# A routed two-layer kernel: sixteen first-stage pieces, expert weights loaded earlier, and the last tiles taken by ScalarE

### What is the reference?

```python
h = gelu(einsum('bnd,hd->bnh', x, fc1_w) + fc1_b)            # 128 -> 512
shared = einsum('bnh,sh->bns', h, fc2_w) + fc2_b              # 96 outputs for all
expert_x = einsum('bnh,bph->bnp', h, experts_w[indices]) + experts_b[indices]   # 32 by sequence
y = concatenate([shared, expert_x], -1)

scores = y @ router_w.T                                       # 8 experts
top_v, top_i = top_k(scores, 2)
w = softmax(top_v)
for e in range(8):
    out += gelu(y @ w1[e].T) @ w2[e].T * (weight of e in w)   # 128 -> 512 -> 128
return x + out
```

### What was edited?

Stage one now has sixteen pieces of two sequences. In PE's program rank(p-2) stands between the two halves of up(p), so two pieces behind. DVE's order for piece p is y_first(p-1), place_pairs(p-2), expert_low(p-3), choose and mark of p-1; the first list is counted at piece 11 and written at piece 12. There are four buffers of down weights (`CB`) and eight of rows (`YB`), each half as large. The bias products stand behind up(0) and behind down(1). SP loads the weights of the first three tiles before it waits for any scatter. Behind stage one, DVE does the counts of the second list and place_pairs of the last piece ahead of the first tile_low.

In the tail ACT evicts the tiles from 20 on (`BY_ACT`), DVE counts the finished tiles up to 19 and PE those behind, and SP issues the stores. DVE sums as soon as tile 19 has landed.

```diff
-PIECES = (2, 2) + (4,) * (CHUNKS - 1)
-NP = len(PIECES)
+PER = 2
+NP = SEQS // PER
-LIST_PIECE = (5, 7, LAST)
+LIST_PIECE = (LAST - 6, LAST - 2, LAST)
-XB, YB, WB, PB, RB = 3, 4, 4, 5, 3
+XB, CB, YB, WB, PB, RB = 3, 4, 8, 4, 5, 3
+BY_ACT = TILES - 3
...
             def load_cexp(p, experts):
-                wait(sp, a_down, p - 1)
+                wait(sp, a_down, p - CB + 1)
...
+            for p in range(2, NP, 2):
+                experts = registers(itok_row[0:1, p * PER:(p + 2) * PER], 0, CEXP - 1)
+                load_cexp(p, experts[0:PER])
+                if p <= EXP:
+                    load_expert(p - 2)
+                    load_expert(p - 1)
+                load_cexp(p + 1, experts[PER:])
...
+                if p == NP - 2:
+                    sp.wait_ge(s_list, 1)
+                    sp.wait_ge(s_wlo, EXP)
+                    sp.sem_inc(s_go, 1)
+                    listed(0, LIST_WIDE[0])
+                    for t in range(LIST_WIDE[0]):
+                        load_weights(t)
...
                 for t in range(LIST_START[n], LIST_START[n + 1]):
-                    if (t - LIST_START[n]) % 4 == 0:
+                    if n and (t - LIST_START[n]) % 4 == 0:
                         listed(t, min(t + 4, LIST_START[n + 1]))
                     pick(t)
-                    if t == 0:
-                        sp.wait_ge(s_wlo, EXP)
-                    load_weights(t)
+                    if n:
+                        load_weights(t)
...
+            for c in range(CHUNKS):
+                sp.wait_ge(s_fin, c + 1)
+                sp.dma_start(by_token(out)[:, c, :], z[:, c, 0, :]).then_inc(s_out, 16)
...
         def _(act):
...
-            def tile_done(t):
-                act.wait_ge(s_zout[t % RB], 16 * scattered(t))
-                act.sem_inc(s_done, 1)
+            def flat(t):
+                act.wait_ge(c_down, t + 1)
+                act.wait_ge(c_rows, t)
+                width = blocks(t) * P
+                act.activation(yT[:, 0:width], results_of[t % 2][:, 0:width], ACT.Copy).then_inc(c_flat, 1)
+
+            def rows_of(t):
+                act.wait_ge(c_turn, t + 1)
+                act.wait_ge(s_zout[t % RB], 16 * scattered(t - RB))
+                for r in range(blocks(t)):
+                    ins = act.activation(rows[:, t % RB, r, :], tr[:, r, :], ACT.Copy, scale=rows_in(t)[:, r, P + 1:P + 2])
+                ins.then_inc(c_rows, 1)
...
-                if t >= 5:
-                    tile_done(t - 5)
-            for t in range(TILES - 5, TILES):
-                tile_done(t)
-            for c in range(CHUNKS):
-                act.wait_ge(s_fin, c + 1)
-                act.dma_start(by_token(out)[:, c, :], z[:, c, 0, :]).then_inc(s_out, 16)
+                if t - 2 >= BY_ACT:
+                    flat(t - 2)
+                    rows_of(t - 2)
+            for t in range(TILES - 2, TILES):
+                flat(t)
+                rows_of(t)
...
         def _(dve):
...
+            def tile_done(t):
+                dve.wait_ge(s_zout[t % RB], 16 * scattered(t))
+                dve.sem_inc(s_done, 1)
+
             def rows_of(t):
                 dve.wait_ge(c_turn, t + 1)
                 if t >= RB:
-                    dve.wait_ge(s_zout[t % RB], 16 * scattered(t - RB))
+                    tile_done(t - RB)
...
             for p in range(NP):
+                if p:
+                    y_first(p - 1)
                 if p >= 2:
                     place_pairs(p - 2)
-                if p:
-                    y_first(p - 1)
-                if p >= 2 and p - 2 == LIST_PIECE[0]:
-                    early_counts(0)
-                    early_list(0)
+                if 3 <= p < EXP + 3:
+                    expert_low(p - 3)
                 if p:
                     choose(p - 1)
                     mark(p - 1)
-                    expert_low(p - 1)
+                if p == LIST_PIECE[0] + 2:
+                    early_counts(0)
+                if p == LIST_PIECE[0] + 3:
+                    early_list(0)
...
             place_pairs(LAST - 1)
-            early_counts(1)
-            picked_low(1)
-            tile_low(0, 0)
             choose(LAST)
             mark(LAST)
+            early_counts(1)
+            place_pairs(LAST)
+            dve.tensor_copy(end_i[:, :], run[:, NP, :]).then_inc(s_end, 1)
+            picked_low(1)
             early_list(1)
+            tile_low(0, 0)
             tile_low(0, 1)
             picked_low(2)
-            place_pairs(LAST)
-            dve.tensor_copy(end_i[:, :], run[:, NP, :]).then_inc(s_end, 1)
             tile_low(1, 0)
-            for t in range(2, TILES):
+            for t in range(2, BY_ACT + 2):
...
-            flat(TILES - 2)
-            rows_of(TILES - 2)
-            flat(TILES - 1)
-            rows_of(TILES - 1)
-
+            for t in range(BY_ACT - RB, BY_ACT):
+                tile_done(t)
...
         def _(pe):
...
-            keep_clock(9)
-            spread_bias(0)
+            keep_clock(8)
             for p in range(NP):
-                up(p)
+                up(p, 0, 2)
+                if p >= 2:
+                    rank(p - 2)
+                up(p, 2, FB)
                 if p == 0:
-                    spread_bias(1)
+                    spread_bias(0)
...
-                down(p, 1, PIECES[p])
-                if p:
-                    rank(p - 1)
+                down(p, 1)
+                if p == 1:
+                    spread_bias(1)
+                    pe.wait_ge(a_bias, 1)
 
             turn_in(0)
+            rank(LAST - 1)
             turn_y(LAST)
+            score(LAST)
             tile_up(0, 0)
+            rank(LAST)
             turn_in(1)
-            score(LAST)
             tile_up(0, 1)
...
+            for t in range(BY_ACT, TILES):
+                pe.wait_ge(s_zout[t % RB], 16 * scattered(t))
+                if t == BY_ACT:
+                    pe.wait_ge(s_done, BY_ACT)
+                pe.sem_inc(s_done, 1)
```

213 lines of the change are left out of this document (105 added, 108 removed).

### What did one profiled run look like?

How to read it: one execution, slowest core, us unless ns; L and a number is a source line. 1 busy time by engine, 2 the same in 40 slices (tenths; PEclk the granted TensorE clock), 3 DMA queues, 4 the chain that set the end, 5 groups by cost and what they waited for, 6 DMA issues and landing times.

```text
span 241.1 us, 3554 instructions
## 1 busy us (share of the span) xinstructions
PE 212.0 (88%) x1107; PEld 168.3 (70%) x1107; DVE 149.9 (62%) x458; ACT 125.8 (52%) x178; POOL 165.4 (69%) x172
## 2 busy tenths in 40 slices
PE   7999999999996269989999999999999999998200
PEld 2768678668766248868888888888888888887100
DVE  3454275366756057869999999986666652213593
ACT  2566745744753026856677666666777623241000
POOL 6306527777777777587878778877887777776710
PEclk9999999999999555999999999999999999999955
DMA  6665546563711695099948966666699918414968
GB/s 171 195 208 169 132 160 198 134 197 123 230 59 45 210 372 234 25 367 366 357 165 284 384 254 238 235 224 230 236 329 371 360 58 263 184 50 137 361 228 325
DMA packets 25860, 53.45 MB, mean 222 GB/s; under 512 B 4936, under 2 KB 11344, under 8 KB 23794
## 3 DMA queue, kind: packets, MB, share of 16 engines
q1 hardware_dynamic: 19648, 42.55, 51.6%
q0 software_dynamic: 4544, 8.54, 10.2%
q10 hardware_dynamic: 1650, 2.16, 2.5%
HBM read 24.34 MB, written 13.02 MB: 155 GB/s over the span
## 4 chain that ended last, share of the span: by engine, by line
POOL 44%; issue 23%; PE 13%; DVE 8%; DMA 7%; ACT 2%; SPq 1%; POOLq 0%; ACTq 0%; DVEq 0%
POOL results L442 28%; POOL slots L435 16%; PE hp L852 4%; PE dd L863 3%; DMA w<-ffn 3%; DMA results<-rows,back_row 2%; PE hp L908 2%; DVE z L832 2%; DVE z L830 2%; PE tr L877 1%; DMA slots<-y_rows,slot 1%; DMA cexp_bias<-in_cexp_b 1%; ACT hs_raw L501 1%; PE misc L841 0%; DVE ffn L725 0%
## 5 line engine op out<-in xcount | busy, mean ns | idle before, releaser
L442 POOL DMA_INDIRECT results<-rows,back_row x78 | 93.0, 1193 | 24.8 <-issue 23.5
L435 POOL DMA_INDIRECT slots<-y_rows,slot x64 | 66.6, 1041 | 37.5 <-DVE slot L632 19.2
L908 PE MATMUL hp<-xs,w 128*128 128x512 f32 x192 | 52.7, 413 | 2.1 <-DMA w<-ffn 2.1
L501 ACT ACTIVATE hs_raw<-hp 128x1024 f32<-128x1024 f32 x32 | 32.8, 1026 | 33.2 <-PE hp L908 33.2
L908 PEld LDWEIGHTS hp<-xs,w 128*128 128x128 f32 x192 | 38.2, 200 | 11.2 <-issue 2.5
L739 DVE TENSOR_TENSOR hs<-hs_raw,hs 128x1024 fp32r<-128x1024 f32 x32 | 39.0, 1219 | 2.8 <-ACT hs L509 2.4
L509 ACT ACTIVATE hs<-hs_raw 128x1024 fp32r<-128x1024 f32 x32 | 33.9, 1061 | 0.5
L467 ACT ACTIVATE hs_raw<-hp,fc_bias 128x512 f32<-128x512 f32 (+1 forms) x36 | 22.8, 640 | 20.3 <-PE hp L852 20.3
L863 PE MATMUL dd<-cond,hs_raw 128*128 128x128 f32 x256 | 32.3, 278 | 0.0
L863 PEld LDWEIGHTS dd<-cond,hs_raw 128*128 128x128 f32 x256 | 30.0, 192 | 0.8 <-issue 0.8
L852 PE MATMUL hp<-xs_raw,fc 128*128 128x512 f32 (+1 forms) x72 | 29.6, 555 | 0.0
(11 more groups left out here) (142 smaller groups left out, 263.6 us busy)
## 6 DMA issues: line engine op xcount, KB each, us to landing
w<-ffn SPq DMA_DIRECT2D x16, 1024.0 KB, 5.5
picked<-slots SPq DMA_DIRECT2D x16, 264.0 KB, 2.8
ffn_raw<-in_wT SPq DMA_DIRECT2D x8, 512.0 KB, 4.7
z<-results SPq DMA_DIRECT2D x8, 512.0 KB, 7.2
narrow_w<-in_wT SPq DMA_DIRECT2D x7, 512.0 KB, 7.5
cond<-in_cexpT SPq DMA_DIRECT2D x32, 64.0 KB, 2.0
x_rows<-in_x SPq DMA_DIRECT2D x1, 2048.0 KB, 10.4
out<-z ACTq DMA_DIRECT2D x8, 256.0 KB, 2.9
```

Source lines behind the costliest of these rows:

```text
L435: pool.indirect_dma_start(out=slots, out_offset=bass.IndirectOffsetOnAxis(ap=slot[:, p, n:n + 1], axis=0), in_=y_rows[:, p % YB, k, r, :], ...
L442: pool.indirect_dma_start(out=results, out_offset=bass.IndirectOffsetOnAxis(ap=back_row[:, t, r:r + 1], axis=0), in_=rows[:, t % RB, r, :] ...
L501: act.activation(hs_raw[:, (NP + t) % 2, 1, g, :], hp[:, g, :], ACT.Gelu).then_inc(c_gelu, 1)
L908: mm = pe.matmul(hp[:, g, n * TILE:(n + 1) * TILE], w[:, t % WB, 0, part, f * P:(f + 1) * P], xs[:, (NP + t) % XB, v, :], start=m == 0, st ...
```

### How long did it take before?

| what | us |
|---|---|
| three timed executions | 244.56, 248.92, 246.32 |
| their median | 246.32 |
| the profiled execution, its own time | 242.82 |
| its span, first to last instruction | 241.10 |
| busy in the span: PE, DVE, ACT, POOL | 212.0, 149.9, 125.8, 165.4 |

### What was predicted before the run?

Bound: POOL's scatters up to the 56th, then PE from turn_in(3). Terms -1.4-5.9+1.7 = -5.6, then -0.9 and -0.5, sum -7.0: 242.82 to 235.8 profiled, plus 3.5 for the median 239.3; range 234 to 246.

### What happened to the run time?

New time over old: 0.966, so faster.

The changed kernel takes 236.95 us (median of four runs, 236.16 to 237.38); the kernel before took 245.50 beside it (244.56 to 248.92). The ratio is 0.966, 95% interval 0.960 to 0.972: faster, by more than the measurement can miss. One execution of the kernel before, 248.92, ran in a slower state, and ratios leave such executions out. 239.3 was forecast, with a range from 234 to 246.

The account below looks back on a forecast made before the run.

Parts of the forecast that it names:

- the chain that was named: Stage one into two: POOL's idle times go, the 56th scatter comes 5.6 us sooner, and turn_in(3) follows it to 98.6.
- the formula for its rival: 14.7+14c+2+17: when PE reaches turn_in(3) if a piece costs c us; passes 98.6 at c = 4.6.
- First scatter: Start of stage one: POOL's first scatter comes at 16.95 instead of 18.37, 1.4 us earlier (bounds 0.4 and 2).
- Idle times: POOL's two waits for slots in stage one go, less the 0.30 that remain each: 5.9 us saved.
- Collisions: Stage one scatters starting inside expert products lengthen, giving back 1.7 us; as a rival, each product costs 0.99, chance 0.12.
- The rule weighed: Stage one, shared SBUF ports: VectorE's expert products are not held by POOL's scatters, only scatters by VectorE; no size of its own.
- Is PE ready?: Before turn_in(3): stage one ends at 77.6, tile 0's rows come by 77, and PE is ready at 94.7, before tile 3's rows.
- So the early weights alone bring nothing at the end.: Stage two's start: loading weights early only lengthens PE's wait before turn_in(3), PE being some 4 us ahead of the rows.
- turn_in(3): Stage two on PE: it moves with the 56th scatter by -5.6 us, from 104.17 to 98.6.
- Tail: End of kernel: POOL's result scatters catch up with the rows, -0.9 us, and the heap of stores shrinks, -0.5.
- VectorE's pace: Rival, pieces 3 to 15: VectorE's chain sets the pace, 5.9 us and more a piece, 258.4 at 6.0; chance 0.10.
- The clock: Rival: PE's clock falls in the wait before turn_in(3), losing 4.7 us, 244.0 in all; chance 0.20.

Follow-up runs that it names:

- rank_late: Changed kernel with rank(p-1) put back to the end of piece p, after its down product: 244.12 us, ratio 0.9986 to the kernel before.
- one_early: Changed kernel with only tile 0's weights loaded early, those of tiles 1 and 2 behind their rows: 238.57 us.
- one_warm: one_early with 14 matmuls on constants filling PE's wait right before turn_in(3): 237.15 us.
- lists_one: Changed kernel with the second list closed after 52 scatters instead of 56 and only tile 0's weights loaded early: 232.84 us.
- late_weights: Changed kernel with the three early loads of weights put back behind the loads of rows: 237.29 us.
- base: Changed kernel with only the assertion shared by all experiments, on the tile numbers SyncE loads for the chunks: 237.31 us.
- early_sums: Changed kernel with the counts of tiles 18 and 19 moved from VectorE to PE: 237.00 us.
- tail_before: Changed kernel with the last three tiles' evictions given back to VectorE, counts and stores back to ScalarE: 238.64 us.
- sums_only: early_sums without POOL's six scatters of tiles 20 to 22: 234.95 us.
- lists_one_tail: lists_one with VectorE evicting tile 20 too, counting tiles 16 and 17 sooner, and PE counting from tile 18 on: 232.89 us.

### Why was the prediction right, and where its steps were not?

**The outcome** was right: faster. Of the chain that was named, the first half came as said: POOL's idle times go, and the rows behind the 56th scatter are there at 98.7 for a forecast of 98.6. The second half did not: turn_in(3) no longer hangs on them, PE comes to it later, at 100.03, held by tile 0. rank_late, with its 56th scatter at 89.53 and no gain, shows the same. The rank's place made the gain possible, and the formula for its rival came out in rank_late (103.8 for 104.25).

**First scatter** (forecast -1.4, measured -0.13). This step failed. With the same start of the program, eleven profiled executions of the changed kernel and its variants have the first scatter between 17.02 and 18.42, 17.95 in the middle; the forecast's 16.95 is the best case. What differs is up(0), here in the changed kernel and then in one_early, where the scatter came at 17.02:

```profile
4.57 3.00 PE L881 MATMUL hp<-xs_raw,fc 128*128 128x256 f32 x8
```

```profile
4.46 1.89 PE L881 MATMUL hp<-xs_raw,fc 128*128 128x256 f32 x8
```

Taken one by one, the first of these matmuls start 0.43 us apart in the changed kernel (4.57, 4.99, 5.42) and the last 0.22 (6.97, 7.19); in one_early all are some 0.22 apart. The eight of keep_clock at the program's start are also 0.43 apart (1.59, 2.03), while the fourteen of the same shape in one_warm took 3.19 together at a clock of 1.00. So the program starts at half the pace, that of 1.2 GHz, although the record of the clock shows 1.00 from the start, and by moving up(0) to the front the change put it there; the forecast priced it at full pace. Why the pace doubles earlier in one execution than in another is not shown. The other 0.25 is a slip: the 1.26 was read from place_pairs to the scatter and added to the rank, from which it is 1.51.

**Idle times** (-5.9): exact. From the first scatter to the 56th it was 78.78 us and is 73.18, -5.6 with the +0.3 of the collisions.

**Collisions** (+1.7, measured about +0.3): this step failed as well, by its size. All eight products now fall into POOL's busy time, as said, but seven cost 0.27 to 0.53 each and not 0.99, since POOL's next scatter begins in the middle of a product each time, and one cost nothing. That is no chance: three steps of 1.26 and one delay of 0.53 make 4.31, and products come every 4.32, so each meets POOL at the same point. The scatters from the second to the 56th are 3.4 us longer than 0.96 each in all, 3.1 before. The two errors, +1.3 and -1.4, cancel, and only by this luck is the 56th scatter at 91.42 for a forecast of 91.5.

**The rule weighed.** Two products and the scatters beside them, from the changed kernel's timeline of all engines:

```profile
22.25 0.96 POOL L445 DMA_INDIRECT slots<-y_rows,slot  x1 [0.30 <-issue]
22.29 1.22 DVE L745 TENSOR_TENSOR ffn<-ffn_raw,ffn 128x1024 fp32r<-128x1024 f32 x1
...
30.82 1.22 DVE L745 TENSOR_TENSOR ffn<-ffn_raw,ffn 128x1024 fp32r<-128x1024 f32 x1
...
31.39 1.48 POOL L445 DMA_INDIRECT slots<-y_rows,slot  x1 [0.30 <-issue]
```

A scatter that begins inside a product is longer by about what is left of it (0.65 left, 0.52 longer); one that began before is not longer, and the product inside it takes its 1.22 as well. All eight took 1216 to 1224 ns while POOL scattered without a pause. The Trainium skill (SBUF — State Buffer, section "SBUF: two separate sides") lets the first to start keep the shared ports to its end, with the other blocked; for a VectorE instruction with two inputs in SBUF it says so only against a GpSimd operation that reads SBUF, a condition that the prediction left out. The trace agrees where the product is first; where the scatter is, VectorE was not held. Whether a scatter counts as such an operation, no run here shows.

**Is PE ready?** (forecast 94.7, measured 100.03). This step failed: "The rows of tile 0 are there by then ... 77". Their load was issued at 79.95 and had landed at 82.9, since I took the 4.37 from the 40th scatter to the load over from before, although the change sends 3 MB through the same DMA engines in between; it became 8.7 us, and 4.5 in one_early, which sends 1 MB. The stretch behind it was right: 17.1 from turn_in(0) to turn_in(3) for a forecast of 17, and 16.6 in lists_one at full clock, so that 6 us at 1.2 GHz cost some 0.5 there: at full clock PE waits 1.55 for VectorE's `xs` (a turned tile's low part) in that stretch, in the changed kernel 0.61.

**"So the early weights alone bring nothing at the end."** In time this fits, as far as late_weights' spread lets one tell: 237.29, base 237.31. But the reason given, a longer wait before turn_in(3), did not come about, because the weights delayed tile 0; where that delay is taken away, the wait comes (2.86 in late_weights, 4.02 in one_early), with the lower clock behind it.

**turn_in(3)** moved by -4.1 for a forecast of -5.6, the difference being PE's readiness.

**Tail** (forecast -1.4, measured -1.3): the sum is right by luck, both terms are off. The first, -0.9 for POOL's lag, all but failed: tile 19's first scatter began 0.9 behind the end of its rows before and 0.8 after, and from the rows to the first sum it was 8.8 and is 8.6 (the 0.3 is about what rows_of(22) had put between). The second, -0.5 for the stores with bounds 0 and 1, is -1.1: from the last sum to the end 3.9 before, 2.8 after.

**From the span to the median.** The sum forecast 235.8 for the profiled execution, which took 237.38; 3.5 were added for the median, which came out 0.4 below that execution. So an error of -1.6 and one of +3.9 stand in the 239.3. The kernel before varies more than its successor (242.3 to 251.9 over all runs shown beside the experiments; base 236.7 to 238.3), and its profiled execution lies at the low end. Why it varies was not tried.

**Rivals.** VectorE's pace: c is 4.32, under the 4.6 from which it would decide, but for two pieces of 5.3 in which the first list is made (the 2 us that the forecast let show); rank_late shows the rival's mechanism at 5.01 with no gain left. The clock: it fell at the end of stage one instead, where the sentence against this rival had placed it, but in a wait of 4.42 and not with PE waiting little. Collisions: the products cost about half of what it needed.

### What carries over to other kernels?

When an engine waits at one point for two chains that end together, shortening either one shows nothing; look at when each would be ready alone, and move both (here +0.2, +1.3 and -4.5 us). A load that is issued early is not free: ask which landings pass through the DMA engines at that time, and send early only what the first step needs. A wait that is removed can come back later as a longer one with a lower clock behind it, and a step that depends on another engine is best placed behind work that doesn't: half an up product between the rank and what it needs was worth the gain of this change, 7 us in the medians.

### What did the runs show of the hardware?

- A GpSimd drain at the program's end is over 9.0 to 9.1 us after the end of its last scatter in the changed kernel, early_sums, one_early, tail_before, lists_one and the kernel before (10.7 in sums_only), though those scatters have landed 3.4 to 5.7 after their start where the trace shows it. It set the end in early_sums and lists_one_tail, where sums and stores were done sooner.
- The first up product took between 1.89 and 3.18 us in executions of the same code. Where it took longest its first matmuls start 0.43 apart, where it took 1.89 all start 0.22 apart; so the pace at the program's start is that of 1.2 GHz, while the record of the granted clock shows 1.00 from the start in all of them.
- The 40th scatter has landed 3.2 us after its start in the kernel before and 3.8 in late_weights (DMA share 0.16 to 0.38 in the stretches beside it), 8.4 in the changed kernel, where 3 MB of weights are loaded beside it (0.98 to 1.05).
- In rank_late, where the loads of weights stood right ahead of tile 0's rows on SP's queue, that load of 264 KB took 9.62 us to land, in the changed kernel 2.92.
